# Index scores of two heads at a time, with the turning rows of both heads in one chunk

## The chip, the cores and the metric

One core of one Trainium2 chip runs the kernel. The metric is the device time of an execution in microseconds, as a median of several executions. The engines are TensorE (PE in the profile, its weight loads PEld), VectorE (DVE), ScalarE (ACT), GpSimd (POOL) and SyncE (SP), which here issues the DMA transfers.

## The reference

Input x has 4 batches of 256 tokens with 256 channels. Four blocks are added to it one after the other: attention, a quantised feed-forward block, attention with an index, a ternary feed-forward block. Each gets x through a gated scan over the tokens. The change is in the index of the third one. There 16 index heads of 128 rows score every pair of tokens, and only the 64 best keys of a query stay allowed:

```
iq = (qr @ idx_wq_b_w.T).reshape(b, s, IH, ID)
iq = jnp.concatenate([_rope(iq[..., :ROPE], cos, sin), iq[..., ROPE:]], -1)
ik = _layernorm(hidden_states @ idx_wk_w.T, idx_kn_w, idx_kn_b)
ik_pe = _rope(ik[:, :, None, :ROPE], cos, sin)[:, :, 0, :]
ik = jnp.concatenate([ik_pe, ik[..., ROPE:]], -1)
iw = hidden_states @ idx_wproj_w.T * IH ** (-0.5)
idx_scores = jnp.einsum('bqh,bhqk->bqk', iw, jax.nn.relu(jnp.einsum('bqhd,bkd->bhqk', iq, ik)))
idx_scores = jnp.where(causal[None], idx_scores, -jnp.inf)
_, top_idx = jax.lax.top_k(idx_scores, TOPK)
```

qr has 192 columns; of an index head's 128 rows the first 64 are turned by the token's angle (rotary), the other 64 stay plain. The keys ik are shared by all heads.

## The kernel before

The program is written out by hand: every engine has its own list of instructions, and they meet at semaphores. Each engine works its list in order. Data lie transposed for the products: rows of a head on partitions, the 1024 tokens (N) along the free axis, in two halves w of 512 columns (HALF).

The index stage stands between the third barrier and the search for the 64 best keys. For each of 16 heads n:

- ScalarE rounds the staged weights to their upper part (`split_q`, L1074), GpSimd takes the lower part (L656). SyncE fetches the next weights as soon as a buffer is free (L466).
- TensorE projects one half into PSUM (`project_q`, `q_products`, L2093 to L2097): five passes of 128x512, the last with a contraction of 64.
- VectorE turns the half: a product with the cosine table (L1630) and a shuffle of rows (L1631). GpSimd multiplies the shuffled rows by the sine table (L677) and adds both (L681) into `iq[x]`. The tables have ones and zeros for the 64 plain rows, so these are carried through the same four operations.
- TensorE scores the head in four steps s, one per batch (`index_scores`). The lower-right part of the causal square, 128 queries by 256 keys, is one product with a contraction of 128 (L2116). The first 128 queries see only the first 128 keys; their second 64 queries of two batches share a bank, one below the other (L2114, 64 output columns each, at even steps). A 32-bit product is two passes in the profile. The four steps have a PSUM bank each (`iscore[s]`, banks 2 to 5).
- ScalarE applies relu in place (`relus`, L1098), VectorE multiplies by the head's weight and adds to `acc` (`accumulate`, L1642). The first product of a step waits for the additions of the same bank from the head before (`i_acc`).

TensorE interleaves: at steps 0 and 2 of head n it first projects a half of head n + 1. Heads 0 to 13 run in a loop of seven rounds of two heads; the last two are written out, and in them the first two attention heads (`stage_q` on ScalarE, then GpSimd's `split_q`) are staged and projected. In the list of ScalarE, `weight_abs(0)` (L1109) stands ahead of head 14's relus, `stage_q(0, 0)` behind them, `stage_q(1, 1)` behind those of head 15. GpSimd has the splits of both attention heads behind the last index head's turn. VectorE turns the second half of the second attention head (`front_q(H + 1, w)`), and then searches `acc` in 8 rounds of MAX8 (L1669) and MATCH_REPLACE8 (L1672). Attention over 8 pairs of heads follows, then the last feed-forward block.

Of the kernel before, what the change touches and what calls it, by code (L numbers as in the profile page):

```python
# [14 lines left out]
P = 128  # L15
# [4 lines left out]
H = 16  # L20
# [48 lines left out]
def adaln_block(nc, a, out):  # L69
# [21 lines left out]
    with ctx:  # L91
# [62 lines left out]
        def gate_buffers(gu, prologue=False):  # L154
# [19 lines left out]
        lnw = k2("lnw", [P, 4])  # L174
        wabs = k2("wabs", [P, 2, H * KVR])
# [110 lines left out]
        s_rec, s_ones = sem("sums_inverted"), sem("ones_ready")  # L286
        s_gtok = sem("gtok_ready")
        s_pause = sem("pause")
# [15 lines left out]
        q_abs, q_whi, q_wlo, q_chunk, q_front, q_ready, q_scores = (sem("q_" + n) for n in (  # L304
            "absorbed_staged", "w_upper", "w_lower", "projected", "rope_front", "ready", "scores"))
# [52 lines left out]
        ADDED = [sum(len(m) for m in SLOTS[:s + 1]) for s in range(4)]  # L358
# [40 lines left out]
        def _(sp):  # L399
# [96 lines left out]
        def _(gp):  # L496
# [53 lines left out]
            for p in range(NP):  # L550
                for s in range(4):
# [10 lines left out]
                    if s == 1:  # L562
# [5 lines left out]
                        if p == NP - 2:  # L568

                            gp.wait_ge(s_gtok, 2 * GATED)  # L570
                            gp.memset(ones0[:, :], 1.0).then_inc(s_ones, 1)
# [55 lines left out]
            for t in range(NT):  # L627
# [19 lines left out]
                if t == 6:  # L647
# [3 lines left out]
                    gp.memset(ones1[:, :], 1.0).then_inc(s_ones, 1)  # L651
# [22 lines left out]
            def rope_q(n, x, w, tab, first=False):  # L674

                gp.wait_ge(q_front, (n * 4) + (2 * w + 2))
                ch.step(gp.tensor_tensor(ish[w][:, :], ish[w][:, :], tab[:, :], ALU.mult))  # L677
                if not first:

                    gp.wait_ge(q_scores, 4 * H if isinstance(n, int) and n > H else (n * 4) - 3)  # L680
                gp.tensor_tensor(iq[x][:, w * HALF:(w + 1) * HALF], ish[w][:, :], it1[w][:, :], ALU.add).then_inc(q_ready, 1)  # L681
# [12 lines left out]

            for w in range(2):
                rope_q(H - 1, 1, w, tabs1)
            split_q(H, 0)
            split_q(H + 1, 1)
            gp.wait_ge(in_i2, 32)
            for w in range(2):  # L700
                rope_q(H, 0, w, tabs2)
# [1646 lines left out]
```

## Time and profile before

| | |
|---|---|
| median of 3 executions | 1029.23 us (1028.78 to 1033.38) |
| profiled execution | 1028.92 us |
| its span | 1027.1 us |
| TensorE, VectorE, ScalarE, GpSimd busy | 86%, 68%, 55%, 45% |
| mean granted TensorE clock | 0.946 |
| index stage, from its first product to the first MAX8 | 628.4 to 746.3 us |

The span is what the profiler saw from the first to the last instruction; the device time is 1.8 us more. In the strips of the page each digit is a 40th of the span, 25.7 us, in tenths of busy time. The index stage fills digits 25 to 29. "Idle before" gives the time that an engine stood still ahead of an instruction, and what ended it.

### The profile page before, as it was taken

The page shows a single profiled execution, that of the slowest core. Times are in us where ns is not written, and L with a number is a line of the kernel's source. Part 1 is how long each engine was busy: PE and PEld are TensorE (multiplying, and loading weights), DVE is VectorE, ACT ScalarE, POOL GpSimd, SP SyncE. Part 2 cuts the span into 40 slices and gives each one's busy share as a digit, 9 for nine tenths or more (in the row PEclk, how much of TensorE's full clock was granted, in tenths as well). Part 3 has the DMA queues.
Part 4 walks back from the last instruction along what each step waited for, and adds up shares of the span by engine and source line. Part 5 has one row for each costly group of instructions (what it writes and reads, how often), then busy time and mean ns, then how long its engine had stood idle before and what let it go on. Part 6 is the DMA issues. An engine that isn't in the chain of part 4 may idle for free.

```text
span 1027.1 us, 14053 instructions
## 1 busy us (share of the span) xinstructions
PE 887.5 (86%) x4440; PEld 651.3 (63%) x4440; DVE 699.5 (68%) x1544; ACT 568.1 (55%) x1443; POOL 460.2 (45%) x398
## 2 busy tenths in 40 slices
PE   4899899998899899999868776999704999999897
PEld 2557677886688678887625564666403776776586
DVE  6784887678766886531467655888497666666554
ACT  2324455656555555575768653333266776777653
POOL 0014656366453564340057626999531545454000
PEclk9999999999999999999989876999756999999999
DMA  6101000100101000030050002000020000000000
GB/s 220 32 0 36 16 27 16 36 26 12 30 1 47 16 26 16 11 149 1 17 202 2 0 32 77 20 20 19 2 93 0 6 7 6 6 7 1 1 12 30
DMA packets 15935, 32.87 MB, mean 32 GB/s; under 512 B 5888, under 2 KB 9216, under 8 KB 14848
## 3 DMA queue, kind: packets, MB, share of 16 engines
q1 hardware_dynamic: 15872, 32.08, 9.2%
q8 instruction: 33, 0.54, 0.2%
q14 instruction: 30, 0.25, 0.1%
HBM read 31.03 MB, written 1.05 MB: 31 GB/s over the span
## 4 chain that ended last, share of the span: by engine, by line
PE 55%; DVE 20%; POOL 8%; ACT 7%; issue 7%; DVEq 1%; ACTq 1%; POOLq 0%; DMA 0%; SPq 0%
PE ps L1807 8%; PE ps L2153 4%; PE ps L1837 4%; POOL ish L677 4%; PE ps L1800 4%; PE ps L1822 3%; PE ps L2188 3%; PE ps L2242 3%; PE ps L1864 3%; PE ps L2161 2%; DVE df L1267 2%; PE ps L1880 2%; PE ps L1841 2%; DVE df L1262 2%; PE ps L1851 2%
## 5 line engine op out<-in xcount | busy, mean ns | idle before, releaser
L1807 PE MATMUL ps<-yhi,whi 128*128 128x512 f32 x192 | 87.9, 458 | 15.1 <-DVEq L1285 8.6
L1807 PE MATMUL ps<-yhi,wlo 128*128 128x512 f32 x192 | 77.2, 402 | 0.0
L1807 PE MATMUL ps<-ylo,whi 128*128 128x512 f32 x192 | 76.8, 400 | 0.0
L1143 ACT ACTIVATE p<-ps,negm 128x128 f32<-128x128 f32 (+1 forms) x128 | 53.0, 424 | 40.1 <-DVE negm L1697 40.1
L714 POOL TENSOR_TENSOR ish<-ish,tabs 128x512 f32<-128x512 f32 x28 | 35.7, 1274 | 87.6 <-DVE ish L1716 87.6
L541 POOL TENSOR_TENSOR rshq<-rshq,tabqs 128x512 f32<-128x512 f32 x16 | 20.6, 1286 | 118.2 <-DVE rshq L1284 118.2
L512 POOL TENSOR_TENSOR nf<-nf,nb 128x256 f32<-128x256 f32 x24 | 22.9, 954 | 106.5 <-DVE db L1241 106.5
L1697 DVE TENSOR_REDUCE negm<-ps 128x1 f32<-128x128 f32 (+1 forms) x128 | 39.8, 353 | 42.5 <-PE ps L2155 42.5
L1098 ACT ACTIVATE ps<-ps 128x384 f32<-128x384 f32 x64 | 25.7, 422 | 68.2 <-PE ps L2116 68.2
L1822 PE MATMUL ps<-wo,ot 128*128 128x256 f32 x256 | 60.7, 380 | 0.7 <-ACT ot L804 0.7
L799 ACT ACTIVATE pta<-ps 128x512 f32<-128x512 f32 x32 | 19.2, 599 | 71.7 <-PE ps L1851 71.6
L1267 DVE RECIPROCAL df<-df 128x256 f32<-128x256 f32 x32 | 56.1, 1752 | 1.1
L1807 PEld LDWEIGHTS ps<-yhi,whi 128*128 128x128 f32 x192 | 36.8, 192 | 26.7 <-DVEq L1285 12.4
L1822 PEld LDWEIGHTS ps<-wo,ot 128*128 128x128 f32 x256 | 48.2, 190 | 8.6 <-ACT ot L804 1.1
L1302 DVE TENSOR_REDUCE negma<-ps 128x2 f32<-128x512 f32 x32 | 22.0, 688 | 45.5 <-PE ps L1841 45.5
L786 ACT ACTIVATE pra<-ps,negma 128x256 f32<-128x256 f32 x64 | 29.9, 479 | 37.8 <-DVE negma L1302 37.8
L681 POOL TENSOR_TENSOR iq<-ish,it 128x512 f32<-128x512 f32 x36 | 46.1, 1279 | 4.0 <-POOL ish L677 2.1
L677 POOL TENSOR_TENSOR ish<-ish,tabs 128x512 f32<-128x512 f32 x36 | 45.8, 1272 | 1.6 <-DVE ish L1631 1.6
L2093 PE MATMUL ps<-qrhi,wihi 128*128 128x512 f32 x64 | 36.3, 566 | 9.3 <-POOL wilo L656 6.1
L1402 DVE TENSOR_TENSOR xtok<-ps,xtok 128x512 f32<-128x512 f32 x32 | 21.9, 686 | 32.4 <-PE ps L1822 32.1
L1807 PEld LDWEIGHTS ps<-ylo,whi 128*128 128x128 f32 x192 | 36.8, 192 | 8.8
L1807 PEld LDWEIGHTS ps<-yhi,wlo 128*128 128x128 f32 x192 | 36.8, 192 | 6.3
(334 smaller groups left out, 2845.9 us busy)
## 6 DMA issues: line engine op xcount, KB each, us to landing
wst<-in_wset SPq DMA_DIRECT2D x16, 384.0 KB, 3.0
hw<-in_hw SPq DMA_DIRECT2D x1, 4608.0 KB, 14.1
ust<-in_w SPq DMA_DIRECT2D x3, 1024.0 KB, 5.2
wvst<-in_wv SPq DMA_DIRECT2D x4, 512.0 KB, 4.0
wo<-in_wo SPq DMA_DIRECT2D x8, 256.0 KB, 2.7
wtern<-in_w SPq DMA_DIRECT2D x2, 1024.0 KB, 5.9
wi<-in_wi SPq DMA_DIRECT2D x16, 128.0 KB, 2.0
kt<-in_kt SPq DMA_DIRECT2D x4, 256.0 KB, 4.3
```

The lines of the kernel that those rows point to most:

```text
L677: ch.step(gp.tensor_tensor(ish[w][:, :], ish[w][:, :], tab[:, :], ALU.mult))
L681: gp.tensor_tensor(iq[x][:, w * HALF:(w + 1) * HALF], ish[w][:, :], it1[w][:, :], ALU.add).then_inc(q_ready, 1)
L714: ch.step(gp.tensor_tensor(ish[q % 2][:, :], ish[q % 2][:, :], tabs2[:, :], ALU.mult))
L1143: act.activation(p1[h][:, cols], score_bank[h][:, cols], ACT.Exp, bias=negm1[h][:, q:q + 1], accum_out=sums1[h][:, q:q + 1]).then_inc(a_ex ...
L1267: ch.step(dve.reciprocal(df[:, j * T:(j + 1) * T], df[:, j * T:(j + 1) * T]))
L1697: dve.tensor_reduce(negm1[h][:, q:q + 1], score_bank[h][:, cols], AX.X, ALU.max, negate=True).then_inc(a_negmax, 1)
L1800: last = pe.matmul(out_[:, :], yt[:, c, w * P:(w + 1) * P], wt[:, c, :], start=(m == 0), stop=(m == 5))
L1807: last = pe.matmul(out_[:, :], wt[x][:, c, mt * P:(mt + 1) * P], yt[:, c, w * HALF:(w + 1) * HALF], start=(m == 0), stop=(m == 5))
L1822: last = pe.matmul(out_bank[:, j * C:(j + 1) * C], ot[:, h, tt * P:(tt + 1) * P], wo[p % 2][:, h, :], start=(h == 0), stop=(h == 1))
L1837: pe.matmul(score_bank[h][:, cols], qn[j][h][:, qs], kn[j][h][:, ks], start=(q == 0), stop=False)
L2093: pe.matmul(bank[:, :], wihi[x][:, 0, :], qrhi[:, 0, cols], start=True, stop=False)
L2153: pe.matmul(bank[:, c0:c0 + width], iqa[p % 2][h][:, s * T + q * P:s * T + (q + 1) * P], kct[:, s * T:s * T + width], start=True, stop=False)
```

## The change

Index heads are worked two at a time, i being the pair and m its chunk pair. The host orders the 256 weight rows of a pair so that one chunk holds the 64 rotary rows of both heads, and the other the 64 plain rows of both. The rotary chunk goes through VectorE and GpSimd (`front_i`, `rope_i`), the plain chunk is copied from PSUM by ScalarE (`plain_copy`). `iqa[x]` holds the two results. In both, head 0 of the pair lies on partitions 0 to 63, head 1 on 64 to 127.

A score is now the sum of a rotary product and a plain product, each with a contraction of 64, accumulated in PSUM. A product needs both operands on the same partitions: head 0's rotary rows meet the keys' rotary rows (partitions 0 to 63 of `ikt`), head 1's need them on 64 to 127. For that there is a second key tile `ikt2`, with the halves of `ikt` swapped, written by four DMA transfers from SyncE's list ahead of the third barrier. Two banks per step are in use (one per head), so a bank is used again two steps later and not four.

TensorE makes both chunks of pair 0 ahead of the loop, and then at every step projects one half of the next pair (rotary at steps 0 and 1, plain at 2 and 3) and scores one step of both heads. The loop has three rounds of two pairs; the last two pairs are written out. The attention heads' weights are staged during pair 6, their halves are projected during pair 7, and `weight_abs(0)` goes behind the last relus. Two semaphores are merged into another, one unused is dropped.

```diff
@@ SyncE, ahead of the third barrier
+            for w in range(2):
+                cols = slice(w * HALF, (w + 1) * HALF)
+                sp.wait_ge(f_hi2, 4 * w + 4)
+                sp.dma_start(ikt2[0:HR, cols], ikt[HR:P, cols]).then_inc(in_k2, 16)
+                sp.dma_start(ikt2[HR:P, cols], ikt[0:HR, cols]).then_inc(in_k2, 16)
@@ GpSimd
             for w in range(2):
-                rope_q(0, 0, w, tabs1, True)
-
-            with gp.Fori(0, PAIRS - 1) as i:
+                rope_i(0, 0, w, True)
+                split_q(2 + w, w)
+            with gp.Fori(0, 3) as i:
                 ch.loop(i, 0, 4)
-                for h in range(2):
-                    split_q(i * 2 + (2 + h), h)
-                    for w in range(2):
-                        rope_q(i * 2 + (1 + h), 1 - h, w, tabs1)
-                ch.close(PAIRS - 1)
-
+                for x in range(2):
+                    m = i * 2 + (x + 1)
+                    rope_i(m, 1 - x, 0)
+                    split_q(i * 4 + (2 * x + 4), 0)
+                    rope_i(m, 1 - x, 1)
+                    split_q(i * 4 + (2 * x + 5), 1)
+                ch.close(3)
             for w in range(2):
-                rope_q(H - 1, 1, w, tabs1)
-            split_q(H, 0)
-            split_q(H + 1, 1)
+                rope_i(PAIRS - 1, 1, w)
+                split_q(H + w, w)
@@ ScalarE
+            def relus(i, s):
+                act.wait_ge(q_scores, i * 4 + (s + 5))
+                for h in range(2):
+                    part = iscore[2 * (s % 2) + h][:, s % 2 * P:384]
+                    act.activation(part, part, ACT.Relu).then_inc(i_relu, 1)
+
+            def plain_copy(m, x, w, first=False):
+
+                act.wait_ge(q_chunk, m * 4 + (w + 3))
+                if not first:
+                    act.wait_ge(q_scores, m * 4)
+                act.activation(iqa[x][1][:, w * HALF:(w + 1) * HALF], chunk_bank[w][:, :], ACT.Copy).then_inc(q_plain, 1)
...
+            for s in range(4):
+                relus(PAIRS - 2, s)
+                if s == 1:
+                    stage_q(0, 0)
+                if s >= 2:
+                    plain_copy(PAIRS - 1, 1, s - 2)
+            stage_q(1, 1)
+            for s in range(4):
+                relus(PAIRS - 1, s)
             weight_abs(0)
@@ VectorE
+            for s in range(4):
+                if s < 2:
+                    front_first(0, s)
+                accumulate(PAIRS - 1, s)
             for w in range(2):
-                front_q(H + 1, w, tabc2)
-            dve.wait_ge(i_acc, 6 + 6 * H)
+                front_first(1, w)
+            dve.wait_ge(i_acc, PER + PER * PAIRS)
@@ TensorE
             def project_q(n, x, w, first=False):
 
                 pe.wait_ge(q_wlo, n + 1)
-                if not first:
-                    pe.wait_ge(q_front, n * 4 + (2 * w - 2))
+                if x:
+                    pe.wait_ge(q_front, n * 2 + 2 * w)
+                elif not first:
+                    pe.wait_ge(q_plain, n + (w - 1))
                 q_products(chunk_bank[w], x, w).then_inc(q_chunk, 1)
...
+            def index_scores(i, x, s):
+
+                pe.wait_ge(q_ready, i * 2 + (1 if s < 2 else 2))
+                pe.wait_ge(q_plain, i * 2 + (1 if s < 2 else 2))
+                pe.wait_ge(i_acc, i * PER + (ADDED[s + 2] if s < 2 else PER + ADDED[s - 2]))
+                rotary, plain = iqa[x]
+                regions = [(slice(P, 384), slice(0, P), (s * T + P, P), (s * T, T))]
                 if s % 2 == 0:
+                    regions += [(slice(0, P), slice(j * HR, (j + 1) * HR), ((s + j) * T + HR, HR), ((s + j) * T, P))
+                                for j in range(2)]
+                for cols, outs, (q0, qn_), (k0, kn_) in regions:
+                    for n, (rows_, keys_) in enumerate(((rotary, (ikt, ikt2)), (plain, (ikt2, ikt)))):
+                        for h in range(2):
+                            rows = slice(h * HR, (h + 1) * HR)
+                            last = pe.matmul(iscore[2 * (s % 2) + h][outs, cols], rows_[rows, q0:q0 + qn_],
+                                             keys_[h][rows, k0:k0 + kn_], start=n == 0, stop=n == 1)
+                last.then_inc(q_scores, 1)
+
+            for x in range(2):
+                for w in range(2):
+                    project_q(x, x, w, True)
+            pe.sem_inc(q_scores, 4)
+            pe.wait_ge(in_k2, 64)
+            with pe.Fori(0, 3) as i:
+                for x in range(2):
                     for s in range(4):
+                        project_q(i * 4 + (2 * x + 2 + s // 2), s // 2, s % 2)
+                        index_scores(i * 2 + x, x, s)
+            for i in (PAIRS - 2, PAIRS - 1):
                 for s in range(4):
-                    if s % 2 == 0:
-                        project_q(n + 1, 1 - h, s // 2)
-                    index_scores(n, h, s)
-
-            for w in range(2):
-                project_q(H + 1, 1, w)
+                    project_q(2 * i + 2 + s // 2, s // 2, s % 2)
+                    index_scores(i, i % 2, s)
@@ host
+    iqb = iqb.reshape(PAIRS, 2, 2, DR, QR).transpose(0, 2, 1, 3, 4).reshape(H, P, QR)
```

## Rows read from the trace of the kernel before

**Rows 1.** The page: busy time of each engine.

```profile
PE 887.5 (86%) x4440; PEld 651.3 (63%) x4440; DVE 699.5 (68%) x1544; ACT 568.1 (55%) x1443; POOL 460.2 (45%) x398
```

**Rows 2.** Busy time by stretch: PE, PEld, DVE, ACT, POOL; granted clock, DMA share, GB/s.

```profile
628.40:640.20 11.80, 11.80 (x26) 7.08 (x27) 5.09 (x12) 1.26 (x3) 10.73 (x13) 0.50 0.48 164
640.30:728.50 88.20, 80.98 (x375) 51.87 (x373) 71.48 (x175) 30.49 (x75) 83.62 (x73) 1.00 0.07 18
728.60:735.80 7.20, 7.20 (x18) 4.24 (x18) 2.57 (x6) 0.84 (x2) 0.00 (x0) 0.53 0.01 2
746.30:784.80 38.50, 4.93 (x16) 3.51 (x16) 37.51 (x165) 24.54 (x18) 10.34 (x8) 0.50 0.19 62
```

**Rows 3.** Chain of waits between 640 and 728 us, shares by line.

```profile
by line: POOL ish L677 40.2%; issue 38.9%; POOL wilo L656 11.0%; POOL iq L681 7.5%; POOLq L676 0.9%; POOLq L680 0.8%; POOLq L687 0.6%; POOLq L45 0.5%; POOLq L655 0.3%
```

**Rows 4.** Chain, two weight splits of one parity: start, us, what.

```profile
669.04 0.73 POOL wilo L656
...
680.94 0.73 POOL wilo L656
```

**Rows 5.** Timeline of TensorE, half a head: start, us, instruction.

```profile
653.36 0.59 PE L2093 MATMUL ps<-qrhi,wihi 128*128 128x512 f32 x1
...
654.02 0.40 PE L2095 MATMUL ps<-qrlo,wihi 128*128 128x512 f32 x1
654.26 0.39 PE L2096 MATMUL ps<-qrhi,wihi 128*128 128x512 f32 x1
...
655.00 0.44 PE L2114 MATMUL ps<-ikt,iq 128*64 128x128 f32 x4
655.37 1.13 PE L2116 MATMUL ps<-ikt,iq 128*128 128x256 f32 x4
656.15 0.59 PE L2093 MATMUL ps<-qrhi,wihi 128*128 128x512 f32 x1
```

**Rows 6.** Chain at the end of the index stage, to the search.

```profile
728.53 10.04 issue
...
744.95 0.63 DVE it L1630
...
746.30 1.68 DVE top L1669 x6
```

**Rows 7.** Groups by line and shape; the first is the page's.

```profile
L799 ACT ACTIVATE pta<-ps 128x512 f32<-128x512 f32 x32 | 19.2, 599 | 71.7 <-PE ps L1851 71.6
...
L677 POOL TENSOR_TENSOR ish<-ish,tabs 128x512 f32<-128x512 f32 x21 | 26.7, 1271 | 0.0
...
L1642 DVE SCALAR_TENSOR_TENSOR acc<-ps,iw,acc 128x256 f32<-128x256 f32 x41 | 17.8, 475 | 0.0
...
L1098 ACT ACTIVATE ps<-ps 128x384 f32<-128x384 f32 x20 | 9.5, 475 | 38.9 <-PE ps L2116 38.9
...
L1074 ACT ACTIVATE wihi<-wi 128x256 fp32r<-128x256 f32 x10 | 4.1, 413 | 0.3
```

**Rows 8.** Timeline of TensorE: full and 64-row products; short passes.

```profile
161.99 1.02 PE L1837 MATMUL ps<-kn1a,qn1a 128*128 128x256 f32 x4
162.85 1.03 PE L1837 MATMUL ps<-kn1b,qn1b 128*128 128x256 f32 x4
163.80 1.13 PE L1841 MATMUL ps<-kr,qr 64*128 64x256 f32 x8
164.87 0.66 PE L1851 MATMUL ps<-ident,pra 128*128 128x128 f32 x4
...
558.04 1.15 PE L1965 MATMUL ps<-hw 128*64 128x64 f32 x16
```

**Rows 9.** Timeline at the start of the stage: TensorE, and SyncE's issues.

```profile
628.38 0.80 PE L2093 MATMUL ps<-qrhi,wihi 128*128 128x512 f32 x1 [3.19 <-POOLq L321]
...
636.56 0.69 PE L2114 MATMUL ps<-ikt,iq 128*64 128x128 f32 x4
...
628.73 1.29 SPq L460 DMA_DIRECT2D tabs<-in_tabs  x1
```

More of the change, by code:

```diff
@@ L357, in adaln_block @@
         WIDTH = (P, T, T, P, T, T)
-        ADDED = [sum(len(m) for m in SLOTS[:s + 1]) for s in range(4)]
+        ADDED = [2 * sum(len(m) for m in SLOTS[:s + 1]) for s in range(4)]
+        PER = 12
+        QF, QR0 = 2 * H, H
         NP = PAIRS
@@ L672, in _, with rope_i @@
                              pattern=[[0, 2], [-1, P]], channel_multiplier=1).then_inc(i_init, 1)
[L674 to L677 removed]
+            def rope_i(m, x, w, first=False):
+                gp.wait_ge(q_front, m * 4 + (2 * w + 2))
+                ch.step(gp.tensor_tensor(ish[w][:, :], ish[w][:, :], tabs1[:, :], ALU.mult))
@@ new lines, in accumulate @@
+            def accumulate(i, s):
+                for h in range(2):
+                    dve.wait_ge(i_relu, i * 8 + (2 * s + h + 1))
+                    if h:
+                        dve.wait_ge(i_acc, i * PER + (PER + (ADDED[s - 1] if s else 0) + len(SLOTS[s])))
+                    else:
+                        dve.wait_ge(i_acc, i * PER + ADDED[s])
+                    for m in SLOTS[s]:
+                        packed, width = m % 3 == 0, WIDTH[m]
+                        src, tt = (iwp, s // 2) if packed else (iw, 2 * s + 1)
+                        cols = slice(0, P) if packed else slice(P, 384)
+                        wcol = src[:, tt, 2 * i + h:2 * i + h + 1] if isinstance(i, int) else src[:, tt, bass.ds(i * 2 + h, 1)]
+                        dve.scalar_tensor_tensor(acc[:, m, 0:width], iscore[2 * (s % 2) + h][:, cols], wcol, acc[:, m, 0:width],
+                                                 ALU.mult, ALU.add).then_inc(i_acc, 1)
@@ L1645, in _ @@
             dve.wait_ge(in_i, 32)
             for w in range(2):
-                front_q(0, w, tabc1, True)
+                front_i(0, w, True)
             dve.wait_ge(i_init, 7)
-            with dve.Fori(0, PAIRS - 1) as i:
-                for h in range(2):
-                    n = i * 2 + h
+            with dve.Fori(0, 3) as i:
+                for x in range(2):
                     for s in range(4):
-                        if s % 2 == 0:
-                            front_q(n + 1, s // 2, tabc1)
-                        accumulate(n, s)
@@ L1656, in _ @@
-            dve.wait_ge(in_i2, 32)
-            for h in range(2):
-                n = H - 2 + h
-                for s in range(4):
-                    if s % 2 == 0:
-                        front_q(n + 1, s // 2, tabc2 if h else tabc1)
-                    accumulate(n, s)
+                        if s < 2:
+                            front_i(i * 2 + (x + 1), s)
+                        accumulate(i * 2 + x, s)
+            for s in range(4):
+                if s < 2:
+                    front_i(PAIRS - 1, s)
+                accumulate(PAIRS - 2, s)
@@ L1664, in _ @@
+            dve.wait_ge(in_i2, 32)
+            for s in range(4):
+                if s < 2:
+                    front_first(0, s)
+                accumulate(PAIRS - 1, s)
             for w in range(2):
-                front_q(H + 1, w, tabc2)
-            dve.wait_ge(i_acc, 6 + 6 * H)
+                front_first(1, w)
+            dve.wait_ge(i_acc, PER + PER * PAIRS)
             for r in range(TOPK // 8):
@@ L2144, in scores1 @@
                 w = s // 2
-                pe.wait_ge(q_ready, max(q_index(p, h, w) for h in range(2)) + 1)
+                pe.wait_ge(q_ready, max(q_index(p, h, w) for h in range(2)) + 1 - QR0)
                 if p == 0:
```

116 lines of the change are left out of this document (48 added, 68 removed).

## The prediction

> **What bounds the kernel now.** I read the page first: the span is 1027.1 us, and TensorE is busy for 86% of it (887.5 us) [rows 1]. That is an average over stages, so the table by stretch comes next [rows 2]. The change touches the index stage, 628.4 to 746.3. There GpSimd is busy 83.6 of 88.2 us in the long middle stretch and TensorE 81.0. Two engines are nearly full, and the chain of waits says which one sets the pace: between 640 and 728 it holds no TensorE piece at all, only GpSimd's rotary lines, its weight split and "issue" [rows 3]. One cycle of GpSimd shows why. A head costs it four operations of 1.27 for the rotary turn of two 512-column halves [rows 7], plus 0.73 for the split, and its own gaps: two splits of the same parity lie 11.90 us apart (669.04, 680.94), and that is two heads [rows 4]. TensorE by itself would be faster. In a stretch where it hardly waits, half a head takes it 2.79 us (653.36 to 656.15) [rows 5], so two heads 11.16.
>
> The end of the stage is the second find [rows 6]. GpSimd reaches the weight split for the first attention head late and ends it at 728.53; TensorE restarts then, at a granted clock of 0.53 [rows 2], and the chain shows 10.04 us of issue. Only then, behind ScalarE's last relu, comes the next split, and two product halves and VectorE's turns stand between it and the top-64 search, whose first MAX8 starts at 746.30. After that VectorE alone sets the pace to 784.8 [rows 2]; nothing there changes.
>
> **The change on GpSimd, VectorE and ScalarE.** One chunk now holds the 64 turning rows of two heads, the other their 64 plain rows. For two heads GpSimd turns 2 halves and not 4: 4 x 1.27 + 2 x 0.73 = 6.5 us, and with its gaps about 7. VectorE loses two of four turns (1.35 each, 744.95 to 746.30 in [rows 6]) and keeps 12 additions, at most 0.475 each: 2.7 + 5.7 = 8.4. ScalarE keeps 8 relus (at most 0.475) and 2 splits (0.41), and gets 2 plain copies of 128x512, which I price like L799's copies of that shape, 0.60: 5.8 [rows 7]. All three stay under TensorE's 11, so they cost nothing while that cover stands, and GpSimd drops out of the chain.
>
> **The change on TensorE.** The 5 passes of each product half stay, and so does their number. The score product of one head (contraction 128) becomes two of contraction 64, a rotary and a plain one, so two heads have 4 where they had 2; head 0 lies on rows 0 to 63 and head 1 on rows 64 to 127. The question is whether the two row groups run together. The trace has that form in the first block: L1841, eight passes of 64x256 in two row groups, takes 1.07 us to the next instruction, where four passes of the full form (L1837) take 0.86 (161.99 to 162.85) [rows 8]. Eight one after the other would take 1.72. So a pair of passes costs 0.215, as one full pass does, and 0.21 is left for the change of array shape. Column groups run together as well: four passes of 128x128 on two column halves (L2114) take 0.37 and not 4 x 0.108 + a change [rows 5].
>
> The price of a change of shape: half a head is 5 x 0.235 (654.02 to 654.26) + 2 x 0.11 + 4 x 0.215 = 2.25 and takes 2.79 with three changes, so 0.18 each. In the new order the product's last pass is already 64 rows by 128 columns, the shape of the large score products behind it, so two changes are enough for an odd step: 1.175 + 0.86 + 0.36 = 2.40. An even step adds a third change and the packed block: 16 passes of 64 rows, 64 columns out and 128 moving. With all four quarters together that is 4 x 0.108 = 0.43; row groups together and column groups one after the other, 8 x 0.108 = 0.86; all one after the other, 1.73. I take 0.65: heads together, and the second quarter's rotary product beside the first quarter's plain one, as L2114's halves run. Even step 2.40 + 0.18 + 0.65 = 3.23. Two heads: 2 x (2.40 + 3.23) = 11.26, against 11.90 now; 10.8 and 11.7 with the two nearer ends, 13.4 with the far one.
>
> On the order in which passes may start, the Trainium skill (TensorE: Matmul & The Clock Gate, part 3) says that products start and end in program order even when they overlap on different tiles. By that 0.43 is out of reach, since the second quarter is issued behind the first one's plain product, and 0.65 is the least.
>
> **Waits that the change adds.** A score bank comes back after 2 steps and not 4. From the end of an even step's scores to its last addition: a relu, 4 additions, some 0.2 between engines, about 2.6 us. TensorE has in between a product half, a score block and a product half, 1.35 + 1.05 + 1.35 = 3.8. The odd step's additions stand behind VectorE's turn: from the same point 2.6 + 1.35 + 0.95 = 4.9, and they are asked for at 3.8 + 1.9 + 1.35 = 7.0. Both are hidden, with 1 to 2 us of cover; behind that wait TensorE's whole queue would stand. The plain copy stands behind two relus on ScalarE and is asked for a step later. The swapped keys are 4 copies between partitions behind the last f_hi2 on SyncE; two of them are issued in the last 2 us ahead of the barrier at 628.3, and two issues of tables took 1.29 us there [rows 9]. I take nothing, at worst 1 us; the first scores, which need these keys, come 10 us later. The four semaphore renames cost nothing.
>
> **Start and end.** TensorE now makes 4 product halves before any score, at half clock: three took 8.18 us (628.38 to 636.56), so four 10.9, to 639.3 [rows 9]. The row of this stretch shows 0.50 to 640.2 and 1.00 after it [rows 2]; 1 us at half speed costs 0.5. Eight pairs: 639.8 + 8 x 11.26 = 729.9. The weights for the attention heads are staged during pairs 6 and 7, so no split is late and TensorE has no gap at which the clock falls. What is late next is VectorE: last pass 0.2, two relus 0.8, last addition 0.6, two turns 2.7 = 4.3. The search starts at 734.2 and not 746.3: 12.1 us earlier. The weight sum that GpSimd's and VectorE's later work needs is now taken after the last relu (about 2 us) and is asked for when the first of 8 search rounds ends, 38.5 / 8 = 4.8 us after the search starts [rows 2]: hidden. Of these, some 5 come from the faster pairs (8 x 0.65), the rest from the stalls and the half clock after 724.
>
> The profiled execution took 1028.92 (the median of the three is 1029.23). 1028.92 - 12.1 = 1016.8, so 1017.
>
> **Rivals.**
> A, issue becomes the bound. Two heads have 84 passes where they had 52, and the packed block is 16 short ones. L1965's 16 short passes took 1.15 us [rows 8], 72 ns each, though they move only 64 columns. At that rate the packed block takes 1.15: + 0.50 in each of 16 even steps, 8.0 us, so 1024.8. For it: these rows are the nearest in the trace to so many short passes in a row. Against it: they start with a change of shape, and in the new order many of the 16 could be issued ahead, while the large products run.
> The Trainium skill (same page, part 1) has the sequencer at about 62 ns per product where the decoder is off; 16 x 0.062 = 0.99 would make it 5.4 us, or 1022.2, as an estimate by that page.
> B, the other side: the heads' products don't run together. If the 64x64 tiles go one after the other (no row shows four of them), 1.73 - 0.65 = 1.08 in 16 steps, 17.3 us: 1034. From 1.40 us for the block on, the change loses. If the large ones do too, another 32 x 0.86 = 27.5 us, 1062; against that stands L1841.
> C, bank reuse is not hidden: some 0.5 us in each of 32 steps, 16 us, and the time is 1033. It decides from 0.37 us a step; against it the 1 us of cover.
> D, packed block at 0.43: 8 x 2 x 0.22 = 3.5 more, 1013.4.
>
> **How the numbers follow.** Forecast 0.57, A or a mix of small new waits 0.22, D 0.10, B 0.06, C 0.05. I call 0.5% (5.1 us) what a measurement can tell from no change. Faster: forecast, D and two thirds of A with the smaller waits, 0.82; same 0.10; slower, most of B and C, 0.08. The range goes from D, 1013, to 1026, which takes in A with 1 us of waits; what is left out is B, C and a little below.
>
> **What would show it.** GpSimd gone from the chain between 640 and 730 and TensorE in its place; a pair of heads every 11.3 us; large score products x8 in about 0.9 us and the packed x16 in about 0.65; no TensorE idle over 1 us and clock 1.00 from 640 to the last score; MAX8 first at about 734; 38.5 us of search as before. Wrong if the pair takes 12 us or more, or if TensorE idles for an addition or a plain copy.

## The result, and the profile after

| | device time, median of runs | lowest to highest |
|---|---|---|
| kernel before | 1031.31 us (4 runs) | 1028.78 to 1033.77 |
| kernel after | 1012.75 us (4 runs) | 1009.81 to 1016.34 |

The ratio of the two is 0.9829, with a 95% interval of 0.9803 to 0.9856. In a later series the kernel after took 1012.97 us and the kernel before 1027.24, a ratio of 0.9852 (0.9832 to 0.9873). So by the ratios the change saves 15 to 18 us. The profiled execution of after took 1013.26 us, with a span of 1011.5 and a mean granted clock of 0.948; that of before took 1028.92 with a clock of 0.946. The prediction said 1017.0, with a range of 1013 to 1026: the measured median stands at its lower end, 0.25 us under it.

The busy times first, beside [rows 1]. GpSimd has lost 39 us of work (460.2 to 420.9), TensorE has 253 instructions more and yet 8 us less busy time.

```profile
PE 879.5 (87%) x4693; PEld 648.6 (64%) x4696; DVE 678.9 (67%) x1496; ACT 574.1 (57%) x1459; POOL 420.9 (42%) x366
```

By stretch, with the columns of [rows 2]: the first product halves, the pairs of heads, the tail, and the search.

```profile
629.90:636.40 6.50, 6.47 (x13) 3.72 (x13) 2.25 (x6) 0.00 (x0) 5.64 (x8) 0.50 0.81 267
636.50:725.90 89.40, 89.40 (x681) 57.49 (x679) 58.17 (x143) 37.25 (x96) 55.22 (x51) 1.00 0.07 21
726.00:730.00 4.00, 0.67 (x3) 0.50 (x2) 3.36 (x9) 2.55 (x4) 1.06 (x1) 0.83 0.00 0
730.10:769.00 38.90, 4.93 (x16) 3.51 (x16) 37.91 (x167) 24.54 (x18) 10.94 (x9) 0.50 0.19 62
```

In the middle stretch TensorE is busy for all of the 89.4 us and GpSimd for 55.2. The stretch of stalls and half clock that stood behind it in [rows 2] (728.6 to 735.8) is gone. The chain of waits between 640 and 725 says the same; in [rows 3] it was all GpSimd and "issue", now it is all TensorE. L2139 to L2143 are the five product passes and L2168 the score products:

```profile
by line: PE ps L2168 43.1%; PE ps L2143 15.8%; PE ps L2139 15.7%; PE ps L2142 8.6%; PE ps L2141 8.6%; PE ps L2140 8.5%
```

TensorE's timeline over an even step, 655.29 to 658.32 (start, us, instruction; to be read beside [rows 5]; iq1a holds the turning rows of both heads, iq1b their plain rows):

```profile
655.29 0.51 PE L2139 MATMUL ps<-qrhi,wihi 128*128 128x512 f32 x1
...
656.10 0.39 PE L2142 MATMUL ps<-qrhi,wihi 128*128 128x512 f32 x1
656.42 0.49 PE L2143 MATMUL ps<-qrhi,wilo 64*128 64x512 f32 x1
656.43 0.70 PE L2168 MATMUL ps<-ikt,iq1a 64*128 64x256 f32 x3
656.97 0.38 PE L2168 MATMUL ps<-ikt,iq1b 64*128 64x256 f32 x1
656.97 0.38 PE L2168 MATMUL ps<-ikt,iq1a 64*128 64x256 f32 x1
657.18 0.59 PE L2168 MATMUL ps<-ikt,iq1b 64*128 64x256 f32 x3
657.71 0.46 PE L2168 MATMUL ps<-ikt,iq1a 64*64 64x128 f32 x8
657.98 0.41 PE L2168 MATMUL ps<-ikt,iq1b 64*64 64x128 f32 x8
658.32 0.50 PE L2139 MATMUL ps<-qrhi,wihi 128*128 128x512 f32 x1
```

Three things are to be seen. The first score pass starts 0.01 us after the last product pass, which has the same shape. Head 0's passes are listed first, but they need rows 0 to 63, where this product pass works, so the early one must be head 1's: in e3 below, where both heads use rows 0 to 63, the first score pass comes 0.34 us later. The eight large passes (64x256) take two at a time, 0.215 us for a pair by their starts. And the sixteen packed passes (64x128) with the change of shape behind them take 0.61 us, 657.71 to 658.32; without that change (0.18) they take 0.43, which is 4 x 0.108. Their order is odd too: the program lists, for each of two quarters, first the turning products (iq1a) and then the plain ones (iq1b), but all eight passes of iq1a start ahead of the first of iq1b. So the second quarter runs beside the first, and all four 64x64 tiles of the array work together.

The chain at the end of the stage, to the search ([rows 6] before):

```profile
725.22 0.90 PE ps L2168 x5
...
726.14 0.38 ACT ps L1115
...
726.54 0.50 DVE acc L1688
...
727.53 0.62 DVE it L1672
728.15 0.71 DVE ish L1673
...
730.09 1.68 DVE top L1715 x6
```

The search starts at 730.09 and not at 746.30. Taken from the stage's first product (629.93 here, 628.38 before), the stage fell from 117.9 to 100.2 us, by 17.8. The profiled executions differ by 15.7 because after's stage began 1.55 us later and its end, from the first MAX8 on, took 0.6 us more.

### The profile page after: what moved, and what is told of

Its sections match the earlier page's. It is cut to its first block, busy times and chain, and to the rows that moved or that the text cites. A ratio compares the mean times of both kernels' runs of the same rounds, so it can differ in the third digit from the quotient of the medians.

```text
span 1011.5 us, 14340 instructions
## 1 busy us (share of the span) xinstructions
PE 879.5 (87%) x4693; PEld 648.6 (64%) x4696; DVE 678.9 (67%) x1496; ACT 574.1 (57%) x1459; POOL 420.9 (42%) x366
## 4 chain that ended last, share of the span: by engine, by line
PE 65%; DVE 21%; ACT 7%; POOL 3%; issue 2%; DVEq 1%; ACTq 1%; DMA 0%; SPq 0%; POOLq 0%
PE ps L1853 8%; PE ps L2202 4%; PE ps L1883 4%; PE ps L1846 4%; PE ps L2168 4%; PE ps L1868 3%; PE ps L2237 3%; PE ps L2291 3%; PE ps L1910 3%; PE ps L2143 3%; PE ps L2210 2%; DVE df L1302 2%; PE ps L1926 2%; PE ps L1887 2%; PE ps L2139 2%
## 5 line engine op out<-in xcount | busy, mean ns | idle before, releaser
L728 POOL TENSOR_TENSOR ish<-ish,tabs 128x512 f32<-128x512 f32 x28 | 35.7, 1274 | 88.2 <-DVE ish L1762 88.2
L1115 ACT ACTIVATE ps<-ps 128x384 f32<-128x384 f32 (+1 forms) x64 | 24.1, 420 | 50.6 <-PE ps L2168 50.6
L2202 PE MATMUL ps<-kct,iq 128*128 128x256 f32 (+1 forms) x128 | 32.2, 369 | 8.2 <-DVE biasb L1736 8.2
L664 POOL TENSOR_TENSOR wilo<-wi,wihi 128x256 fp32r<-128x256 f32 x32 | 23.4, 733 | 36.6 <-ACT wihi L1090 36.6
L2237 PE MATMUL ps<-wvo,ot 128*128 128x256 f32 x128 | 35.9, 402 | 0.6 <-ACT ot L1196 0.6
## 6 DMA issues: line engine op xcount, KB each, us to landing
hw<-in_hw SPq DMA_DIRECT2D x1, 4608.0 KB, 14.9
```

Source lines behind the costliest of these rows:

```text
L728: ch.step(gp.tensor_tensor(ish[q % 2][:, :], ish[q % 2][:, :], tabs2[:, :], ALU.mult))
L2202: pe.matmul(bank[:, c0:c0 + width], iqa[p % 2][h][:, s * T + q * P:s * T + (q + 1) * P], kct[:, s * T:s * T + width], start=True, stop=False)
L2237: last = pe.matmul(o_bank(t)[:, j * C:(j + 1) * C], ot1[:, tt * P:(tt + 1) * P], wvo[:, p, :], start=True, stop=True)
```

## The experiments

For each kernel the table gives the distance of two pairs of heads, the length of the stage in the profiled execution (first product half to first MAX8, by the timeline, whose MAX8 starts 0.11 us ahead of the chain's) and its device time. A pair is taken in the steady part of the stage; in before the first three took 13.96, 11.15 and 11.62 us, the first of them mostly at half clock.

| kernel | a pair, us | stage, us | time, us | ratio to before, 95% |
|---|---|---|---|---|
| before | 11.90 | 117.8 | 1031.31 | 1 |
| after | 10.88 | 100.1 | 1012.75 | 0.9829 (0.9803 to 0.9856) |
| after, again | 10.88 | 99.7 | 1012.97 | 0.9852 (0.9832 to 0.9873) |
| e1, tail alone | 11.9 | 106.2 | 1018.77 | 0.9887 (0.9850 to 0.9924) |
| e2, tail undone | 10.88 | 106.6 | 1018.33 | 0.9911 (0.9877 to 0.9946) |
| e3, one row group | 16.1 | 142.1 | 1054.77 | one execution |
| e4, head outer | 11.35 | 103.5 | 1013.22 | one execution |
| e5, 64-row pass third | 12.44 | 112.5 | 1023.89 | one execution |
| e6, relu doubled | 10.88 | 104.3 | 1017.69 | one execution |
| e7a, filled front | 10.88 | 103.2 | 1011.04 | 0.9832 (0.9808 to 0.9856) |
| e7b, filled search | 10.88 | 101.2 | 1013.99 | 0.9858 (0.9838 to 0.9879) |
| e8, before without sine | 11.1 | 109.3 | 1022.39 | one execution |
| e9, weights first | 10.88 | 98.9 | 1010.25 | 0.9825 (0.9802 to 0.9848) |
| e10, filled front, weights first | 10.88 | 98.5 | 1009.01 | 0.9803 (0.9779 to 0.9828) |

Some cautions. The stage's start is not the same from one execution to the next: in twelve of these traces (all but e7a and e10, which change the stage ahead) the first product half starts between 626.19 and 631.06, for which more or less half clock in the stage ahead is the likely reason. So a single time says less than the stage's length in the trace. And the series ran on different chips; the kernel before, run beside each, had medians between 1027.24 and 1031.31, so ratios compare better than times. The length of a stage holds the clock at its own front as well: where the first product halves met half clock for longer, it is longer by that.

**e1 and e2: the end of the stage by itself.** The change holds two things, the scoring of two heads and the earlier staging of the attention heads' weights. e1 puts the second alone into the kernel before:

```diff
+            split_q(H, 0)
             for w in range(2):
                 rope_q(H - 1, 1, w, tabs1)
-            split_q(H, 0)
...
-            weight_abs(0)
             for s in range(4):
                 relus(H - 2, s)
-            stage_q(0, 0)
+                if s == 0:
+                    stage_q(0, 0)
             for s in range(4):
                 relus(H - 1, s)
-            stage_q(1, 1)
+                if s == 0:
+                    stage_q(1, 1)
+            weight_abs(0)
```

> The kernel before, one head at a time, with only the order at the end changed: the first two attention heads are staged behind the first relu of heads 14 and 15, GpSimd splits them around head 15's turn, and the first weight sum is taken after the last relu. Theory (the gain has two independent halves): the stall of 4.1 us, the half clock behind it and the 9 us between the last score and the search go; the search starts at about 735 instead of 746.3, 11 us of gain, about 1018. The stretch up to head 14 keeps its 11.9 us for two heads. Rival (the gain is the pairs' and the end would only wait for GpSimd in another place, since GpSimd paces the heads): the search starts after 742, gain under 4 us.

e2 takes it out of the kernel after (`stage_q(0, 0)` behind all of pair 6's relus, `stage_q(1, 1)` into the last pair's, `weight_abs(0)` ahead of both, both splits on GpSimd behind the last turns).

> The changed kernel with the late staging of the one before: weight sum ahead of pair 6's relus, first attention head staged behind pair 6's last relu, the second behind pair 7's second step, GpSimd's two splits together. Theory: the pairs keep 10.88 us up to pair 6, then TensorE idles some 2.7 and 2.4 us for the two splits, and if the clock falls at that some 2 to 3 us more: 5 to 8 us slower than the changed kernel, 1018 to 1021. Rival (the end costs nothing once GpSimd is relieved): within 2 us of the changed kernel.

e1's stage is 11.6 us shorter than before's, at the old 11.9 us a pair. Its chain shows what ends it then, GpSimd's last turn (start, us, what):

```profile
733.37 1.27 POOL iq L681
734.73 0.63 DVE it L1632
...
736.07 1.68 DVE top L1671 x6
```

In e2 the late split is back, ScalarE's split for it stands behind relus and GpSimd waits:

```profile
713.28 0.72 POOL wilo L664
714.00 6.97 issue
721.01 0.73 POOL wilo L664
```

TensorE waits 2.70 and 2.21 us for the two splits. It restarts at 721.78, and from 723.0 to 726.4 the clock is half, by the table of stretches:

```profile
723.00:726.40 3.40, 3.40 (x26) 2.20 (x26) 0.00 (x0) 0.00 (x0) 3.28 (x3) 0.50 0.01 2
```

By stage lengths, the staging is worth 11.6 us in the kernel before and 6.5 in the kernel after; the scoring of two heads is worth 11.2 (117.8 to 106.6) with the late staging and 6.1 (106.2 to 100.1) with the early one. Some 1.3 us of both larger figures are the clock and not the change: in before's execution it was half until 640.2 ([rows 2]), in e1's until 636.3, and before is 1.3 us behind e1 (counted from each one's first product half) long ahead of e1's edit, by these starts of before and of e1:

```profile
676.51 0.59 PE L2093 MATMUL ps<-qrhi,wihi 128*128 128x512 f32 x1
676.67 0.58 PE L2095 MATMUL ps<-qrhi,wihi 128*128 128x512 f32 x1
```

So the two parts overlap by some 4 us: with GpSimd free, part of the stall is gone already. Over half of the saving could have been had by moving a few calls.

**e3: are the two row groups what pays?** Both heads are put on partitions 0 to 63, so head 1 reads head 0's rows and its scores are not the reference's; the number and shapes of the passes are unchanged.

```diff
-                            rows = slice(h * HR, (h + 1) * HR)
+                            rows = slice(0, HR)
```

> The changed kernel with both heads' products on partitions 0 to 63 (head 1 is scored with head 0's rows; same counts and shapes). Theory (the two row groups run together and that pays for the doubled number of products): the large products of a step take 1.73 us instead of 0.86, the packed ones 0.86 instead of 0.43, so a pair of heads takes 10.88 + 4 x 0.86 + 2 x 0.43 = 15.2 us or a little more, and the whole about 1048, slower than the kernel before. Rival (the passes are bound by issue or by something else than the array): a pair stays under 12.

A pair takes 16.1 us and the kernel is slower than before, 1054.77. TensorE's timeline of e3, an even step's end:

```profile
664.48 1.02 PE L2168 MATMUL ps<-ikt,iq1a 64*128 64x256 f32 x4
665.35 1.02 PE L2168 MATMUL ps<-ikt,iq1b 64*128 64x256 f32 x4
666.30 0.65 PE L2168 MATMUL ps<-ikt,iq1a 64*64 64x128 f32 x4
666.79 0.27 PE L2168 MATMUL ps<-ikt,iq1b 64*64 64x128 f32 x1
666.79 0.32 PE L2168 MATMUL ps<-ikt,iq1a 64*64 64x128 f32 x1
...
667.28 0.60 PE L2168 MATMUL ps<-ikt,iq1b 64*64 64x128 f32 x4
667.81 0.50 PE L2139 MATMUL ps<-qrhi,wihi 128*128 128x512 f32 x1
```

Four large passes take 0.87 us and the eight 1.74, one after the other: the two row groups save 0.86 in each step. The packed block takes 667.81 - 666.30 - 0.18 = 1.33, twelve spacings of 0.108 and not the eight that two column groups side by side would need, because the second quarter starts only with the fifth pass of the first (666.79). Per two steps that is 1.72 + 0.90 = 2.62, or 5.2 a pair, as measured (16.1 - 10.9). The theory's 15.2 had missed the four extra spacings of both even steps, 8 x 0.108.

**e4: does the listed order of the heads matter?**

```diff
-                    for n, (rows_, keys_) in enumerate(((rotary, (ikt, ikt2)), (plain, (ikt2, ikt)))):
-                        for h in range(2):
+                    for h in range(2):
+                        for n, (rows_, keys_) in enumerate(((rotary, (ikt, ikt2)), (plain, (ikt2, ikt)))):
```

> The changed kernel with the head as the outer loop of each score block: rotary and plain of head 0, then rotary and plain of head 1. Theory (passes on different tiles start when their own tile is free, whatever their place in the list): no change, 10.88 us a pair. Rival, by the Trainium skill (TensorE: Matmul & The Clock Gate, part 3), products start in the order of the list: head 1's first pass waits for head 0's third or fourth, the large block takes 1.3 to 1.5 us instead of 0.86 and a pair 12.6 us or more, the whole over 1026.

Neither was right in size: a pair takes 11.35 us, where the theory had 10.88 and the rival 12.6 or more. The two heads still run side by side: by the single starts, a second pass starts 0.005 us after the first score pass (663.207, 663.212), though head 1's first pass is the fifth of the list. What is lost is the early start, as TensorE's timeline of e4 shows:

```profile
662.87 0.50 PE L2143 MATMUL ps<-qrhi,wilo 64*128 64x512 f32 x1
663.21 1.13 PE L2168 MATMUL ps<-ikt,iq 64*128 64x256 f32 x8
664.27 0.50 PE L2139 MATMUL ps<-qrhi,wihi 128*128 128x512 f32 x1
```

The first score pass comes 0.34 us after the last product pass and not 0.01, and the step takes 0.11 more, 32 times. A reading that fits after, e3 and e4 is that each tile of the array takes only some passes ahead of their turn, about four, and that a pass beyond that holds back all behind it. This is argued from where the starts fall; no run varied that number. The one time of e4, 1013.22, would hide the loss; the stage, 103.5 against 100.1, shows it.

**e5: what do the changes of shape cost?** The 64-row product pass is issued third, not last, so a step has two changes more.

```diff
+                pe.matmul(bank[:, :], wilo[x][low, 1, :], qrhi[low, 1, cols], start=False, stop=False)
                 pe.matmul(bank[:, :], wihi[x][:, 0, :], qrlo[:, cols], start=False, stop=False)
-                pe.matmul(bank[:, :], wihi[x][:, 1, :], qrhi[:, 1, cols], start=False, stop=False)
-                return pe.matmul(bank[:, :], wilo[x][low, 1, :], qrhi[low, 1, cols], start=False, stop=True)
+                return pe.matmul(bank[:, :], wihi[x][:, 1, :], qrhi[:, 1, cols], start=False, stop=True)
```

> The changed kernel with the 64-row pass third of the five passes of a product half, not last. Same passes, same sums; the array changes shape twice more per step (into the 64-row shape, out of it, and in again for the scores). Theory (a change of shape costs 0.18 us, and the last product pass overlaps the first score pass of the other row group): each step takes 2 x 0.18 longer and loses up to 0.2 of overlap, a pair takes 12.3 to 13.1 instead of 10.88, the whole 1024 to 1030. Rival (the order in which shapes alternate costs nothing): 10.88.

```profile
662.36 0.40 PE L2140 MATMUL ps<-qrhi,wilo 128*128 128x512 f32 x1
662.68 0.50 PE L2141 MATMUL ps<-qrhi,wilo 64*128 64x512 f32 x1
663.12 0.50 PE L2142 MATMUL ps<-qrlo,wihi 128*128 128x512 f32 x1
```

A pair takes 12.44 us, 1.56 more, so 0.39 in each of four steps and, if all of it is the two changes, 0.195 a change, near the prediction's 0.18. The early start of the score passes is gone here too, and e4 priced that at 0.11 a step; e5 alone doesn't tell the two apart. The 0.18, read from the kernel before, where no pass had such a start, speaks for the change. The 64-row pass takes 0.32 and 0.44 between starts here, where two like passes lie 0.235 apart. The Trainium skill (TensorEngine Tiling (Array Packing), Key Properties) says that changing the tiling mode, unlike changing the tile, drains the engine; the trace agrees that a change costs, and puts 0.18 (before) to 0.195 us (e5) on it at 2.4 GHz.

**e6: are the score banks back in time?** Each relu is done twice, once into an unused tile, so the banks come back a relu later.

```diff
+                    act.activation(uround[:, (2 * (s % 2) + h) * 512:(2 * (s % 2) + h) * 512 + 384 - s % 2 * P], part, ACT.Relu)
                     act.activation(part, part, ACT.Relu).then_inc(i_relu, 1)
```

> The changed kernel with every relu of the index scores done once more into a scratch tile ahead of the real one: 0.37 to 0.47 us more ahead of each addition, ScalarE 9.2 us a pair. Theory (the bank comes back after two steps with 1 to 2 us of cover): the pair keeps 10.88 us, or gets at most 0.3 longer. Rival (the two-step reuse is just covered): each even step waits 0.5 us or more and a pair takes over 11.8.

The pair stays at 10.88 us within 0.07 (10.85 to 10.95 from one to the next): the two-step reuse had two more relus, 0.6 to 0.8 us, to spare. The stage is 4.3 us longer all the same. 3.8 of that lies in the front and the first pair and goes with the clock, which stayed at half for the first 14.9 us, with TensorE busy all the while:

```profile
627.50:642.40 14.90, 14.90 (x33) 8.40 (x33) 3.80 (x9) 1.81 (x4) 10.13 (x12) 0.50 0.44 145
```

**e7a, e9, e10: the front of the stage.** The four first product halves of after run at half clock for the most part. e7a keeps TensorE busy in the stage ahead with products that nobody reads, three behind each projection and five behind the last work of the stage:

```diff
+            def fill(bank, n):
+                for _ in range(n):
+                    pe.matmul(bank[:, :], identb[:, :], w1q[:, 0, 0:512], start=True, stop=True)
...
+                fill(ps[7], 3)
...
-            barrier(pe, 3)
+            pe.drain().then_inc(phase, 1)
+            fill(ps[7], 5)
+            pe.wait_ge(phase, 5 * 3)
```

> The changed kernel with filler products in TensorE's waits ahead of the index stage: three 16-bit products of 128x512 after each of the last seven token tiles' projections, and five while it waits at the third barrier. Theory (part of what differs between executions, and of the time, is the half clock in this stage, where the six-pass groups take 3.2 us and not 1.8): the clock stays at full from about 605 on, the index stage starts 3 to 6 us earlier and its first four product halves take 6.3 us and not 9 to 11: 1005 to 1009. Rival (the waits are on VectorE and ScalarE, and the filler itself, up to 1.3 us at half clock, stands in the way): same or slower, up to +5.

e9 issues the loop's two first weight loads ahead of the 1 MB load of ust:

```diff
+            for x in range(2):
+                sp.wait_ge(q_wlo, x + 1)
+                sp.dma_start(wi[x][:, :, :], a["wi"][2 + x]).then_inc(in_q[x], 16)
             sp.dma_start(ust[:, :], a["w3"][0]).then_inc(in_u, 16)
-            with sp.Fori(0, PAIRS - 1) as i:
+            with sp.Fori(1, PAIRS - 1) as i:
```

> The two first loads of index weights inside the loop are issued ahead of the 1 MB load of ust, not behind it; nothing else differs from the kernel after. Theory: in the kernel after these weights are late by nothing that matters, since the stage's first product halves run at half clock until 636.5 and the loop's first product (638.97) is only reached then. So 1012.5 to 1013, ratio 0.983 to 0.985, and first product to first MAX8 some 99.7 to 100.0 us. Rival: TensorE waits there for the split weights in the kernel after too (they land at 637.33); then the loop starts up to 2 us earlier and the stage takes some 98 us, 1010.8.

e10 is e7a with e9's order of loads.

> The kernel of e7a (extra products in the stage ahead, whose result nobody reads, so that TensorE enters the scoring stage sooner and at full clock) with the two weight loads ahead of the load of ust. Theory: in e7a the loop's first product waited from 632.4 to 635.3 for weights that landed at 633.93, and the clock fell to half with the wait (until 639.4). With the weights there, the wait goes and the clock stays full: the loop starts about 632.3 by that run's times, eight pairs of 10.88 and a tail of 4.1 end at 723.5, a stage of 98.5 us where e7a took 103.2 and the kernel after 100.05. So about 4.7 us less than e7a's 1011.04: 1006.4, ratio 0.979. Rival: GpSimd's work at the stage's front (the clearing of acc and the first two additions end at 631.6 in e7a) holds the loop instead, and TensorE waits and falls to half clock all the same: stage 101 us or more, 1009 or more.

In e7a the first half starts at 624.97 and the four run at full clock, 1.5 us each. Then TensorE waits 3.97 us for the split of weights that landed late, and what follows until 639.3 is at half clock: first the timeline, then the stretches of e7a.

```profile
635.29 0.79 PE L2152 MATMUL ps<-qrhi,wihi 128*128 128x512 f32 x1 [3.97 <-POOL wilo L664]
```

```profile
625.00:632.50 7.50, 6.27 (x20) 3.39 (x20) 2.69 (x6) 0.00 (x0) 6.17 (x8) 1.00 0.74 248
632.60:639.30 6.70, 4.01 (x13) 2.68 (x13) 1.08 (x3) 1.69 (x4) 3.91 (x4) 0.50 0.09 24
```

So the gain at the front was given back, and the stage took 103.2. With the loads moved (e10) the wait shrinks to 1.11 us and the clock stays full through the stage: timeline, then stretch.

```profile
633.61 0.49 PE L2155 MATMUL ps<-qrhi,wihi 128*128 128x512 f32 x1 [1.11 <-POOL wilo L667]
```

```profile
626.20:722.80 96.60, 93.34 (x692) 59.69 (x692) 62.05 (x153) 39.29 (x99) 60.81 (x58) 1.00 0.13 38
```

The stage takes 98.5 us, the number expected. The wait that is left is the rival's: GpSimd clears acc and makes its first additions ahead of that split. The time was 1009.01 and not 1006.4; this execution's stage began 1.2 us later than e7a's, and the rest of the difference is put down to scatter and not shown; by the ratios e10 is 3 us below e7a (0.9803 and 0.9832). In e9 the stage took 98.9, and the theory was that nothing would change. It held for the profiled execution of after, but the other execution of after had full clock from 632.2 and there the weights were late by half a microsecond:

```profile
636.60 0.50 PE L2139 MATMUL ps<-qrhi,wihi 128*128 128x512 f32 x1 [0.50 <-POOL wilo L664]
```

So how much the order of loads is worth hangs on when the clock rises. e9's ratio (0.9825) cannot be told from after's; e10's, 0.9803, is the lowest of all, and its interval (0.9779 to 0.9828) still reaches into that of after's first series (0.9803 to 0.9856), though not into the second's (0.9832 to 0.9873). It is likely 2 to 5 us faster than after, and not shown to be.

**e7b: the front of attention.** Eight products are put behind the last search sum, so that attention's first products find full clock.

```diff
+            for _ in range(8):
+                pe.matmul(ps[6][:, :], ident[:, :], kct[:, 0:512], start=True, stop=True)
```

> The changed kernel with eight filler products (32-bit, 128x512, two passes each) on TensorE behind the third weight sum, in the last 13 us of the search. Theory: attention starts at full clock instead of rising 7.4 us after its first exponential; these 7.4 us hold 5.4 us of TensorE work at half speed, so 2 to 3 us are gained: 1010 to 1011. Rival: the filler runs at half clock for 14 us and delays the first attention scores by a microsecond, or the clock falls again: within 1 us of the changed kernel.

The clock was full from 763.1 on and fell to half at 773.4 all the same, until 776.8, behind a wait of 3.38 us on TensorE. From the first exponential to the end the kernel took 242.1 us, as after did (242.4 and 242.1). No gain.

**e8: was GpSimd the pace before?** The kernel before without GpSimd's product with the sine table (and its loop bookkeeping), so the turned rows are not the reference's.

```diff
-                ch.step(gp.tensor_tensor(ish[w][:, :], ish[w][:, :], tab[:, :], ALU.mult))
```

> The kernel before without GpSimd's product with the sine table in the index stage, for every head (the shuffled rows are added unscaled). GpSimd then has 3.3 us a head instead of 5.8. Theory (GpSimd paced the heads, and TensorE alone needs 2.79 us for half a head): two heads take 11.16 instead of 11.90, so of the changed kernel's 10.88 only 0.28 a pair is TensorE's own saving. Rival (another engine or a wait paces them too): 11.6 or more.

The pair falls from 11.90 to 11.1, and the chain between 645 and 700 changes hands:

```profile
by line: PE ps L2113 38.6%; PE ps L2094 15.4%; PE ps L2111 13.4%; PE ps L2093 8.5%; PE ps L2092 8.3%; PE ps L2091 8.1%; PE ps L2090 8.0%
```

So of the 1.02 us a pair that the change saves, 0.8 are GpSimd's leaving the path, and 0.2 are TensorE's own.

## Why the prediction was right, and where its sum was off

**What bounds the kernel: right.** GpSimd set the pace ([rows 3, 4]), e8 shows it, and behind it stood TensorE at 11.1 us, close to the 11.16 read from [rows 5].

**Side engines: right.** GpSimd, VectorE and ScalarE work 55.2, 58.2 and 37.3 us in 89.4; per pair that is 6.7, 7.1 and 4.5, below the 7, 8.4 and 5.8 of the sum. TensorE waits for none of them; the waits in this stage are theirs for TensorE and for each other (engine, line, what it waited for, us in total, times, longest):

```profile
ACT ps L1115 <- PE ps L2168: 49.1, 31, 2.4
POOL wilo L664 <- ACT wihi L1090: 23.5, 14, 2.6
DVE acc L1688 <- ACT ps L1115: 22.7, 23, 1.6
```

**A step of TensorE: one term too large.** The odd step took 2.41 (forecast 2.40), with two heads' passes together and two changes. The even step took 3.03 (forecast 3.23). The term that failed is the packed block, taken at 0.65 and measured at 0.43: mechanism D, which had been given a chance of 0.10 where the forecast's own order had 0.57. I had reasoned that the second quarter could only run beside the first one's plain product, since it is listed behind it. The timeline shows otherwise: the first turning passes of both quarters start within 0.03 us of each other (657.709 to 657.742, by the single starts). The rule cited for it, that products start and end in program order (the Trainium skill, TensorE: Matmul & The Clock Gate, part 3), does not hold in this trace, and the measurement decides. What stands against a free order is e3, where a tile with more than three passes still to start does hold the others up. A pair is 10.88 and not 11.26, and 8 x 0.38 = 3.0 us of the miss is this.

**The front: too long by 2.4.** From the first product half to the loop 11.4 us were forecast (628.4 to 639.8) and 9.0 were taken (629.93 to 638.97). I had priced all four halves at half clock, since [rows 2] showed it until 640.2. In after's execution it was half until 636.5, as the second row of the stretches shows. In other executions with the same product halves at the front it rose at 631.5 (e9), 632.2 (after again) and 642.5 (e6). The term was read from one execution and treated as the code's.

**The tail: right.** 4.3 us forecast from the last pass to the search, 4.1 taken (726.0 to 730.09), and it is the same chain: two relus, the last additions, two turns.

**The start: not in the sum.** The stage began 1.55 us later than before's. The swapped key copies are not the cause: they are issued at 627.85 and 628.35, ahead of the weight split at 628.39 that releases the stage, and the same front began at 627.89 in the other execution of after. It lies within the spread of the stage ahead (626.19 to 631.06), and at worst 1 us had been allowed for the copies. The 1.29 us that this allowance cites from [rows 9] is one issue of a table, and not two.

Together: 734.2 - 3.0 - 2.4 - 0.2 + 1.55 = 730.1, where the search did start. That the time comes so near the range's end is in part luck: both misses went the same way, and the later start, which the copies did not cause, took 1.55 us of them back.

**Where the gain comes from.** The prediction's "some 5 come from the faster pairs (8 x 0.65), the rest from the stalls and the half clock after 724" had the stage's saving at 12.1; it is 17.8, and e1 and e2 price the scoring at 6.1 to 9.9 and the staging at 6.5 to 10.3, with 3.8 in common, once the 1.3 us of the clock are taken off. The pairs are best priced beside e1, where the stalls are gone. These are the first product of the loop and the one behind the last scores in e1, and the first of the loop in after:

```profile
635.26 0.80 PE L2095 MATMUL ps<-qrhi,wihi 128*128 128x512 f32 x1
...
730.14 0.58 PE L2095 MATMUL ps<-qrhi,wihi 128*128 128x512 f32 x1
638.97 0.50 PE L2139 MATMUL ps<-qrhi,wihi 128*128 128x512 f32 x1
```

Eight pairs take 94.9 us in e1 and 87.0 in after, 7.8 less. The front takes 9.0 and not 5.5, 3.6 more, because four product halves and not two stand ahead of the loop. From there to the search it is 4.0 and not 5.8, 1.9 less. That makes the 6.1 that are left of the scoring when the staging is early.

**The rivals.** A, issue as the bound, is refuted: sixteen passes start within 0.41 us, 26 ns each, where [rows 8] had 72 and A needed 1.15 us for them. B would have been slower than before, and e3 shows its mechanism at 1054.77, in one execution: had the row groups not run together, the change would have lost 24 us. C, banks not back in time, is refuted by e6. D is what happened.

## What to carry to other kernels

When a product contracts over 64 rows, put a second, independent one on the other 64 partitions: the pair costs what one does, and products that fill one 64x64 tile each run four at a time, as long as the listing does not give one tile many passes in a row (four went well here, eight in e3 did not; where the limit lies between them is argued, not measured). Keep passes of one array shape next to each other, as each change costs about 0.19 us, and with an unchanged shape a pass on the other row group can start at once. Before restructuring, mend the late split or load at the end of the stage, since here a few moved calls gave some 10 of the 17.8 us; and compare such changes by a stage's length in the trace, because the stage's start moved by up to 5 us between executions, and look at the clock at the stage's own front, which made 3.8 us of difference in e6.

## What the hardware showed that I had not expected

- All four 64x64 tiles work at once with their passes listed in another order: sixteen passes of 128 columns in 0.43 us, with starts 6 to 20 ns apart within a group of four.
- A 64-row score pass on the other row group starts 0.01 us after the last product pass of 0.22, not after its end.
- The lead is limited: in e3 the second quarter started with the fifth pass of the first and the block took twelve spacings, not eight; in e4 the first score pass came 0.33 us later.
- The clock can stay at 1.2 GHz through a long busy stretch: 6.6 us of back-to-back passes after the stage's start in after, 14.9 us in e6. In e7a it fell to it with a wait of 3.97 us on TensorE.
